# DLRM tower on one core: the Gram parts of tile 2 ahead of the layers of tile 1, the last part's sums moved by TensorE, and the ids added first

**Trace summary.** One profiled execution on the slowest core, in us unless ns is written; L12 is line 12 of the kernel. 1 busy time (PEld: TensorE's weight loads), 2 busy tenths in 40 slices (PEclk: granted clock), 3 DMA queues, 4 the chain that ended last, 5 costly groups with the idle time before them and its releaser, 6 DMA issues.

```text
span 132.9 us, 1860 instructions
## 1 busy us (share of the span) xinstructions
PE 106.4 (80%) x674; PEld 92.5 (70%) x674; DVE 64.7 (49%) x110; ACT 67.6 (51%) x129; POOL 76.8 (58%) x87
## 2 busy tenths in 40 slices
PE   0699999989988799999998998873399675703991
PEld 0385686666857599999897997762399675603991
DVE  5599999577959336776225325233004304220020
ACT  5399798799897245869626534333010413320101
POOL 2788778777778778778778778777772000040000
PEclk9999999999999999999999999999558999655579
DMA  3997466255893122123223122123221000001000
GB/s 71 303 256 179 75 201 184 69 182 125 231 369 110 46 53 64 46 65 97 58 74 100 39 64 58 41 62 83 71 59 39 5 0 0 0 13 47 0 0 1
DMA packets 5690, 11.76 MB, mean 88 GB/s; under 512 B 2582, under 2 KB 3050, under 8 KB 5682
## 3 DMA queue, kind: packets, MB, share of 16 engines
q1 hardware_dynamic: 3080, 6.52, 16.1%
q0 software_dynamic: 2528, 5.07, 15.7%
q10 hardware_dynamic: 74, 0.07, 0.2%
HBM read 10.86 MB, written 0.00 MB: 82 GB/s over the span
## 4 chain that ended last, share of the span: by engine, by line
PE 66%; SPq 10%; DMA 8%; ACT 5%; issue 4%; DVE 3%; ACTq 2%
PE ps_gram L310 23%; PE ps_gram L365 15%; PE ps_h_bank L392 12%; SPq L237 9%; DMA dots<-sums_even 3%; DMA dense<-in_r_dense_features 3%; PE ps_h_bank L403 3%; ACT sums_even L703 3%; PE ps_act L344 2%; PE ps_dve L344 2%; PE ps_gram L301 2%; ACTq L723 2%; PE ps_h_bank L378 2%; DMA dots<-table 2%; DVE table L565 2%
## 5 line engine op out<-in xcount | busy, mean ns | idle before, releaser
L282 POOL DMA_INDIRECT rows<-in_cold,cold_rows x76 | 74.3, 977 | 25.0 <-issue 22.2
L365 PE MATMUL ps_gram<-vecs 128*128 128x108 f32 x256 | 32.5, 281 | 5.7 <-DVE vecs L515 2.8
L365 PEld LDWEIGHTS ps_gram<-vecs 128*128 128x128 f32 x256 | 30.6, 196 | 7.3 <-ACT vecs L644 2.9
L310 PE MATMUL ps_gram<-one_hot,table_hi 125*128 125x512 f32 x58 | 23.8, 430 | 1.8 <-issue 1.8
L392 PE MATMUL ps_h_bank<-dots,w_dots 128*128 128x128 f32 x96 | 16.6, 351 | 10.1 <-DMA dots<-table 5.4
L527 DVE TENSOR_TENSOR one_hot<-ps_gram,row_id 125x1024 fp32r<-125x1024 f32 (+1 forms) x22 | 23.0, 1095 | 0.8 <-PE ps_h_bank L301 0.8
L392 PEld LDWEIGHTS ps_h_bank<-dots,w_dots 128*128 128x128 f32 x96 | 15.9, 261 | 10.7 <-DMA dots<-table 5.6
L310 PE MATMUL ps_gram<-one_hot,table_lo 125*128 125x512 f32 x58 | 22.7, 411 | 0.0
L565 DVE COPY table<-ps_gram 27x216 f32<-27x216 f32 (+1 forms) x20 | 9.2, 459 | 15.2 <-PE ps_gram L365 15.0
L703 ACT COPY sums_even<-ps_gram 27x216 f32<-27x216 f32 (+1 forms) x20 | 9.4, 470 | 12.1 <-PE ps_gram L365 12.0
L310 PEld LDWEIGHTS ps_gram<-one_hot,table_hi 125*128 125x128 f32 x58 | 10.9, 197 | 6.2 <-issue 3.3
(11 more groups left out here) (45 smaller groups left out, 95.0 us busy)
## 6 DMA issues: line engine op xcount, KB each, us to landing
table<-in_tbl SPq DMA_DIRECT2D x6, 448.0 KB
rows<-in_cold,cold_rows POOLq DMA_INDIRECT x76, 2.5
w_dots<-in_w_dots SPq DMA_DIRECT2D x1, 768.0 KB, 5.3
table<-in_tbl SPq DMA_DIRECT2D x1, 560.0 KB
w_dense<-in_w_dense SPq DMA_DIRECT2D x1, 512.0 KB, 3.9
w<-in_W_top SPq DMA_DIRECT2D x1, 512.0 KB, 8.1
table<-in_tbl SPq DMA_DIRECT2D x6, 52.0 KB
dense<-in_r_dense_features SPq DMA_DIRECT2D x1, 256.0 KB, 4.2
```

Of the source, the lines that this page charges most:

```text
L282: pool.indirect_dma_start(out=rows[:, t % ROW_SETS, n, :], out_offset=None, in_=ins["cold"], in_offset=bass.IndirectOffsetOnAxis(ap=cold_r ...
L310: return pe.matmul(ps_pick[:, i % 2, :], part[0:KP, (STEP_AT[i] + k) % PART_STEPS, :], one_hot[0:KP, (STEP_AT[i] + k) % HOT_STEPS, :], sta ...
L365: last = pe.matmul(ps_gram[:, part % 2 * BANKS + g // PER_BANK, c0:c0 + COLS], vecs[:, t % 2, p0:p0 + QUADS, :], vecs[:, t % 2, p0:p0 + QU ...
```

**Timings so far.**

- runs: 134.63 us (median), 133.74, 137.7
- profiled execution: 134.76 us, of which the span from first to last instruction is 132.9 us
- PE, PEld: 106.4 us busy (80%), 92.5 us (70%)
- DVE, ACT: 64.7 us (49%), 67.6 us (51%)
- POOL: 76.8 us (58%)
- mean granted clock of TensorE: 0.923
- chain that ended last: PE 66%, SP's queue 10%, DMA 8%, ACT 5%, DVE 3%

**Reference program.**

```python
sd = jnp.einsum('bfd,bd->bf', sparse_values, dense_features)
ss = jnp.einsum('bfd,bgd->bfg', sparse_values, sparse_values)
iu, ju = jnp.triu_indices(F, k=1)
pairs = ss[:, iu, ju]
...
h = jnp.concatenate([z, r_dense_features], axis=1)     # z = dense, sd, pairs
h = jnp.maximum(h @ W_top1 + b_top1, 0.0)              # 607 -> 512
h = jnp.maximum(h @ W_top2 + b_top2, 0.0)              # 512 -> 256
y = h @ W_top3                                         # 256 -> 1
```

**Change tried.**

- The order on PE: Gram parts 2 and 3 of tile 2 with their transposes come before `layer_1(1)`; in tile 3, `transposes(3, 3)` moves ahead of `layer_1_dense(3)` and `transposes(3, 5)` ahead of the first half of part 3. DVE and ACT read in the new order.
- Of tile 3, the strips by DMA carry parts 0 to 2 only, are issued after part 2's sums, and are shared by SP (5) and POOL (4); ACT issues none. Part 3's sums are moved by nine products on PE with shifted identities (`shift`), which add up in one PSUM bank, and one copy on DVE into `dots`.
- `layer_2(3)` has its results in banks of `ps_gram`, and does two products of the DVE half before it waits for DVE's part of `relu_1`.
- On DVE, the row numbers of the gathers are made before a memset of the padding. DVE also makes `shift` (a memset and a copy) after `w1_fold`.

```diff
+        shift = sb("shift", [SLOTS, 2 * P])
...
+        ps_moved = ps_dve[:, 0, 0:STEPS * PITCH]
...
+        def h2_places(t):
+
+            return (ps_h2_dve, ps_h2_act) if t < TILES - 1 else (ps_gram[:, 0, 0:P], ps_gram[:, 1, 0:P])
...
-            n = STRIP_ROWS[q]
-            return (dots[STRIP_AT[q]:STRIP_AT[q] + n, t].rearrange("p h j m -> p (h j m)"),
-                    sums[t % 2][0:n, q].rearrange("a h j g s -> a (h j g s)"))
+            n, parts = STRIP_ROWS[q], PARTS if t < TILES - 1 else PARTS - 1
+            return (dots[STRIP_AT[q]:STRIP_AT[q] + n, t, 0:parts].rearrange("p h j m -> p (h j m)"),
+                    sums[t % 2][0:n, q, 0:parts].rearrange("a h j g s -> a (h j g s)"))
...
             def move_strips(t, strips):
-                sp.wait_ge(s_sums_dve, chunks_to(t, PARTS - 1))
-                sp.wait_ge(s_sums_act, chunks_to(t, PARTS - 1))
+                last_part = PARTS - 1 if t < TILES - 1 else PARTS - 2
+                sp.wait_ge(s_sums_dve, chunks_to(t, last_part))
+                sp.wait_ge(s_sums_act, chunks_to(t, last_part))
...
-            move_strips(3, range(0, STRIPS, 3))
+            move_strips(3, range(0, STRIPS, 2))
...
-            pool.wait_ge(s_sums_dve, chunks_to(t, PARTS - 1))
-            pool.wait_ge(s_sums_act, chunks_to(t, PARTS - 1))
-            for q in range(2, STRIPS, 3):
+            pool.wait_ge(s_sums_dve, chunks_to(t, PARTS - 2))
+            pool.wait_ge(s_sums_act, chunks_to(t, PARTS - 2))
+            for q in range(1, STRIPS, 2):
...
-                    pe.wait_ge(s_dots[t], 16 * (STRIPS - STRIPS // 3))
-                    pe.wait_ge(s_dots_pool, 16 * (STRIPS // 3))
+                    pe.wait_ge(s_dots[t], 16 * (STRIPS - STRIPS // 2))
+                    pe.wait_ge(s_dots_pool, 16 * (STRIPS // 2))
+                    pe.wait_ge(s_moved_read, 1)
...
+            def move_last_part():
+
+                t, part = TILES - 1, PARTS - 1
+                pe.wait_ge(s_shift, 2)
+                pe.wait_ge(s_sums_dve, chunks_to(t, part))
+                pe.wait_ge(s_sums_act, chunks_to(t, part))
+                for q in range(STRIPS):
+                    n = STRIP_ROWS[q]
+                    last = pe.matmul(ps_moved, shift[0:n, P - STRIP_AT[q]:2 * P - STRIP_AT[q]],
+                                     sums[t % 2][0:n, q, part].rearrange("a j g s -> a (j g s)"),
+                                     start=(q == 0), stop=(q == STRIPS - 1))
+                last.then_inc(s_moved, 1)
...
+                first = (2, 3) if t == TILES - 1 else ()
                 pe.wait_ge(s_h_act_read, t * 2 + 2)
                 for c in (2, 3):
-                    pe.matmul(ps_h2_act, w2[:, c, P:2 * P], h1[:, c, :], start=(c == 2), stop=False)
+                    pe.matmul(h2_act, w2[:, c, P:2 * P], h1[:, c, :], start=(c == 2), stop=False)
+                for c in first:
+                    pe.matmul(h2_dve, w2[:, c, 0:P], h1[:, c, :], start=(c == 2), stop=False)
                 pe.wait_ge(s_h_dve_read, t * 2 + 2)
-                for c in (2, 3, 0, 1):
-                    last = pe.matmul(ps_h2_dve, w2[:, c, 0:P], h1[:, c, :], start=(c == 2), stop=(c == 1))
+                for c in (0, 1) if first else (2, 3, 0, 1):
+                    last = pe.matmul(h2_dve, w2[:, c, 0:P], h1[:, c, :], start=(c == 2), stop=(c == 1))
...
             gram(2, 1)
             transposes(2, 3)
+            transposes(2, 4)
+            gram(2, 2)
+            transposes(2, 5)
+            gram(2, 3, 0)
+            gram(2, 3, 1)
             layer_1(1)
-            gram(2, 2)
+            transposes(3, 0)
             layer_2(1)
-            transposes(2, 4)
-            gram(2, 3, 0)
             layer_3(1)
-            transposes(2, 5)
-            gram(2, 3, 1)
+            transposes(3, 1)
             layer_1_dense(2)
-            transposes(3, 0)
-            transposes(3, 1)
             gram(3, 0)
             layer_1(2)
             transposes(3, 2)
             layer_2(2)
             gram(3, 1)
             layer_3(2)
+            transposes(3, 3)
             layer_1_dense(3)
-            transposes(3, 3)
             gram(3, 2)
             transposes(3, 4)
+            transposes(3, 5)
             gram(3, 3, 0)
-            transposes(3, 5)
             gram(3, 3, 1)
+            move_last_part()
             layer_1(3)
...
-            nc.vector.memset(vecs[:, 0, :, SLOTS:PITCH], 0.0).then_inc(s_pad, 1)
 
             dve.wait_ge(s_ids, 16)
             nc.vector.tensor_tensor(cold_rows[:, :, :], cold_ids[:, 0:TILES, :],
                                     cold_ids[:, TILES:TILES + 1, :].to_broadcast([P, TILES, NG]), ALU.add
                                     ).then_inc(s_cold_rows, 1)
+            nc.vector.memset(vecs[:, 0, :, SLOTS:PITCH], 0.0).then_inc(s_pad, 1)
...
+            nc.vector.memset(shift[:, :], 0.0).then_inc(s_shift, 1)
+            dve.wait_ge(s_shift, 1)
+            nc.vector.tensor_copy(shift[:, P:P + SLOTS], ident[0:SLOTS, 0:SLOTS]).then_inc(s_shift, 1)
...
+            dve.wait_ge(s_moved, 1)
+            nc.vector.tensor_copy(dots[:, TILES - 1, PARTS - 1].rearrange("p j m -> p (j m)"), ps_moved
+                                  ).then_inc(s_moved_read, 1)
...
-            move_strips(3, range(1, STRIPS, 3))
```

More of the change, by code:

```diff
@@ L168, in build @@
         s_dots_pool = sem("s_dots_pool")
+        s_shift = sem("s_shift")
+        s_moved = sem("s_moved")
+        s_moved_read = sem("s_moved_read")
         s_h1_dve = sem("s_h1_dve")
@@ L395, in layer_1 @@
                     last.then_inc(s_done, 1)
+            def move_last_part():
[9 more added lines that the diff above has]
+                last.then_inc(s_moved, 1)
             def layer_2(t):
+                h2_dve, h2_act = h2_places(t)
+                first = (2, 3) if t == TILES - 1 else ()
                 pe.wait_ge(s_h_act_read, t * 2 + 2)
                 for c in (2, 3):
-                    pe.matmul(ps_h2_act, w2[:, c, P:2 * P], h1[:, c, :], start=(c == 2), stop=False)
+                    pe.matmul(h2_act, w2[:, c, P:2 * P], h1[:, c, :], start=(c == 2), stop=False)
+                for c in first:
+                    pe.matmul(h2_dve, w2[:, c, 0:P], h1[:, c, :], start=(c == 2), stop=False)
                 pe.wait_ge(s_h_dve_read, t * 2 + 2)
-                for c in (2, 3, 0, 1):
-                    last = pe.matmul(ps_h2_dve, w2[:, c, 0:P], h1[:, c, :], start=(c == 2), stop=(c == 1))
+                for c in (0, 1) if first else (2, 3, 0, 1):
+                    last = pe.matmul(h2_dve, w2[:, c, 0:P], h1[:, c, :], start=(c == 2), stop=(c == 1))
                 last.then_inc(s_h2_dve, 1)
                 for c in (0, 1):
-                    last = pe.matmul(ps_h2_act, w2[:, c, P:2 * P], h1[:, c, :], start=False, stop=(c == 1))
+                    last = pe.matmul(h2_act, w2[:, c, P:2 * P], h1[:, c, :], start=False, stop=(c == 1))
                 last.then_inc(s_h2_act, 1)
@@ L577, in relu_2 @@
                 dve.wait_ge(s_h2_dve, t + 1)
-                nc.vector.tensor_scalar(h2[:, 0, :], ps_h2_dve, b2[:, 0:1], 0.0,
+                nc.vector.tensor_scalar(h2[:, 0, :], h2_places(t)[0], b2[:, 0:1], 0.0,
                                         ALU.add, ALU.max).then_inc(s_h2_dve_read, 1)
@@ L605, in _ @@
             read_sums(2, 1)
+            read_transposed(2, 4)
+            read_sums(2, 2)
+            read_sums(2, 3, 0)
+            read_sums(2, 3, 1)
             relu_1(1)
-            read_sums(2, 2)
+            read_transposed(3, 0)
             relu_2(1)
-            read_transposed(2, 4)
-            read_sums(2, 3, 0)
             read_y(1)
-            read_sums(2, 3, 1)
-            read_transposed(3, 0)
             read_sums(3, 0)
@@ L715, in relu_2 @@
                 act.wait_ge(s_h2_act, t + 1)
[L716 to L723, removed]
+                nc.scalar.activation(h2[:, 1, :], h2_places(t)[1], ACT.Relu, bias=b2[:, 1:2]).then_inc(s_h2_act_read, 1)
             read_sums(0, 0)
@@ L745, in _ @@
             read_transposed(2, 3)
+            read_sums(2, 2)
+            read_transposed(2, 5)
+            read_sums(2, 3, 0)
+            read_sums(2, 3, 1)
             relu_1(1)
-            read_sums(2, 2)
             relu_2(1)
-            read_sums(2, 3, 0)
-            read_transposed(2, 5)
-            read_sums(2, 3, 1)
             read_transposed(3, 1)
@@ L758, in _ @@
             read_sums(3, 2)
+            read_transposed(3, 5)
             read_sums(3, 3, 0)
-            read_transposed(3, 5)
             read_sums(3, 3, 1)
-            move_strips(3, range(1, STRIPS, 3))
             relu_1(3)
```

**After the run.** Run time went down by 8.4%.

The changed kernel takes 122.75 us in the median (121.44 to 123.25, four runs); the kernel before, 134.19 (132.94 to 137.7, four runs). The ratio is 0.916, with a 95% interval from 0.904 to 0.928. The forecast was 118.8 with a range of 117.4 to 124.7: the direction was right and the time lies in the range, 4 us above the likeliest value and near the second case, "the clock falls once". On another chip the changed kernel had 120.97 us (ratio 0.902, interval 0.896 to 0.907), so up to 1.8 of those 4 us go with the chip and the run.

A forecast was written before the change was run, and what follows sets the result against it. PE's waits for strips, paid twice as idle time and slow layers, were taken as the bound. Gains of 4.45 + 2.5 + 5.75 + 2.65 + 0.55 made 15.9 us in the span, so 118.8 us, range 117.4 to 124.7.

The forecast's parts named there:

- the clock falls once: Rival: gaps on PE lower the clock near 105 (123.8 or 124.7 us) or near 77 (121.3); chance 0.33.
- Tile 2 moved ahead: Tile 2's strips start at 82.62 instead of 87.12; its layer 1 loses a 4.45 us wait and 2.5 of slow clock.
- Tile 3 up to the last layer: PE's steps in tile 3 through Gram parts and moving products, with the last layer 1 starting at 109.15.
- The copy: DVE's copy of the moved sums, taken as 0.35 us, ends last before tile 3's layer 1, not the strips (108.4).
- The clock in the last layer: Tile 3's layer 1 runs at full clock, 109.15 to 111.82, worth 2.65 us.
- the signs that the forecast itself named: Forecast wrong if: low clock after 75 us, product not 0.22, last strip after the copy, PE waits for tile 3 gather.
- Ids first: Memset of 0.59 us leaves the row numbers' way; gathers come 0.5 earlier, worth nothing on the path (bounds 0 and 0.5).
- The slower case: Rival: waits for copies lower the clock at 77 and it never comes back, 148 us; chance of slower 0.02.
- strips gain nothing: Rival: waits for ACT's copies hold tile 2's layer 1 at 95, 123.3 us; chance 0.04 together with two clock falls.

The follow-up runs named there:

- The order alone: Changed kernel without the nine products, part 3 of tile 3 by DMA strips on three queues as before, new order on PE kept: 123.56 us.
- the second profile of the changed kernel: Changed kernel unaltered, run again on the chip of the kernel with products over 125 rows: 120.97 us.
- the products over 125 rows: Changed kernel with each of the nine moving products over 125 rows instead of 2 to 26: 119.78 us, against 120.97 for the changed kernel.
- the kernel with the products alone: Changed kernel with the orders of before on PE, DVE and ACT: 134.3 us, against 134.44 for the kernel before.
- the kernel with filling: Changed kernel with eight unused products of the identity with itself in PE's waits of tile 3: 123.92 us.
- the two kernels with filling: Changed kernel with eight unused products in PE's waits of tile 3: identity with itself 123.92 us, dense first-layer weights 121.96 us.
- the base: Changed kernel with moving products over 125 rows, run again beside two kernels built on it: 119.58 us.

**Why the prediction was right, and which term was off.**

**Tile 2 moved ahead: right, by its own steps.** Strips first issued at 82.33 (82.62 forecast), layer 1 of tile 2 at 91.11 (90.9), without a wait and in 2.86 us. The order alone gave about 10.9 us on the chip. A step that I priced a little wrong cancelled out: I had part 2 of tile 2 wait for ACT's copy; in the profile PE waits for rows of batch 4 that the forecast had there at 75.6 and that came 1 us later, while PE itself was 0.85 us earlier than in the profile of before. In the second profile of the changed kernel the rows are there and part 2 waits 1.14 us for ACT's copy, as forecast (1.3); its layer 1 of tile 2 starts at 90.97.

**Tile 3 up to the last layer: right within 0.65 us.** That layer starts at 109.80 against 109.15. Of the 0.65, 0.4 was there when the products began (106.96 against 106.57), and 0.25 is the products (2.41 against 2.16 with their output), the end of which ran at the low clock. The copy ended the wait, not the strips, as said; it took 0.26.

**The clock in the last layer: the term that was off.** The sum took the clock as full to the end. Layer 1 of tile 3 took 5.46 instead of 2.84, 2.6 of the 3.5 us by which the profiled execution (122.37) exceeds its sum (118.84); the rest is the 0.65 and 0.25 in the layers behind. The forecast gave one fall of the clock a chance of 0.33. It happened in each of the eight runs of the changed kernel (mean clock 0.986 in six, 0.972 in two). I judged it by PE's busy share between two rows of before, which had nothing like these products. That reason was wrong: with the gaps filled the clock fell as before, and with the gaps left and the products over 125 rows it stayed. The second case had the products and layer 1 slow; only the end of the products was (2.41 us, not 4.0). So the range held the measured time because it reached up to a case that came for another reason than the one I gave, and that part is luck. By two of the signs that the forecast itself named, its sum was wrong: the clock's row has a low stretch after 75 us, and PE waited for a gather in tile 3 (0.56 us). The kernel without the fall took 119.37 to 119.92 us in seven of its ten runs, so the sum was 0.6 to 1.1 too low even for a full clock; the 0.65 above is of that size.

**Rules against rows.** The nine products took 2.21 us over 2 to 26 rows and 2.22 over 125. The Trainium skill (TensorE: Matmul & The Clock Gate, Why this matters for your kernels) says that a product over 32 rows takes the time of one over 128; the trace agrees. The weight loads of the nine products were busy 3.88 us at 1.2 GHz (the kernel with the products alone) and 2.05 at 2.4 GHz (the changed kernel), in windows of that line alone (PE, PEld, clock, DMA):

```profile
116.63:120.60 3.97, 3.97 (x18) 3.88 (x18) 0.50 0.00 0
106.90:109.20 2.30, 2.21 (x18) 2.05 (x18) 1.00 0.10 24
```

The Trainium skill (TensorE: Matmul & The Clock Gate, LDWEIGHTS) gives a weight load the time of its columns divided by 1.2 (in ns), without the clock in it; the trace does not agree. My measure for the clock was PE's busy share. The Trainium skill (TensorE: Matmul & The Clock Gate, What's actually happening) has the clock follow how busy the PE has been recently. The trace doesn't agree in that form: in the kernel with filling PE was busy without a gap from 107 to 110.5 us, and the clock fell.

**Ids first: nothing against it**: no gain shows, though one of 0.4 us would not have shown either. The reason was incomplete. I had held that no gather ends a wait; PE waited 1.58, 0.26 and 0.56 us for rows in the first profile of the changed kernel, and not at all in tiles 2 and 3 in the second. The start won 0.43 us, and the scatter of the early gathers is larger than that.

**The slower case and "strips gain nothing"** did not come: no new wait before layer 1 of tile 2, and the clock came back each time.

**Open.** The length of the low stretch differs from run to run (108.9 to 115.7 us in the first profile of the changed kernel, mean clock 0.972; in most runs half of it, 0.986), and nothing here shows what decides, nor why the clock fell in one of 22 runs with products over 125 rows. Whether the number of rows matters, or the numbers that pass through them, was not separated: the added rows have zeros as weights but other contents of the buffer as moving data. No number of rows between 26 and 125 was tried, and what makes single early gathers take up to 2 us was not looked into.

**What to carry to other kernels.**

When a wait for a DMA chain is the bound, look at what stands ahead of the chain's first link on the in-order engine, and move ahead everything that needs no result of it: here that was worth about 10.9 us, against 2.4 for a faster last link. In the kernel before the waits of TensorE were paid a second time through the clock, 4 to 5 us of 134; price the two apart by filling the wait with unused dense products. Products over 2 to 26 rows cost the time of full ones here and the clock fell in all 20 runs of the new order that had them; if the rest of the partitions can be had as zeros in the weights, use them.

**What the runs showed that I had not expected.**

The clock fell behind nine float32 products over 2 to 26 rows although PE had no gap for 3 us, in the two kernels with filling (identity or dense), and, but for one run of 22, did not when the same products ran over 125 rows; the profile of the base shows the same waits of 0.90 and 0.44 us around them. And the nine products over 125 rows took no longer: 2.22 us against 2.21.
